# Weight preparation spread over the first batch's transforms and projections, with its stores issued by SyncE

## The chip, the cores and the metric

The kernel runs on 8 cores of one Trainium2 chip. The 32 sequences of the batch are split over the cores, four to a core, and every core runs the same program on its own four; there is no traffic between cores. The metric is the device time of the slowest core, in microseconds (us).

## The reference

One transformer layer on x of shape (32, 2048, 1024). The attention works in the frequency domain: it picks the 64 strongest of 1025 frequencies per head and fills the others with the mean over frequencies.

```python
xn = layernorm(x)
q, k, v = proj(xn, Wq, bq), proj(xn, Wk, bk), proj(xn, Wv, bv)   # 16 heads of 64
q_freq, k_freq, v_freq = rfft(q, axis=2), rfft(k, axis=2), rfft(v, axis=2)
idx = top_k(mean(abs(q_freq), -1), 64)
attn = softmax((q_top.real * k_top.real).sum(-1) / (8 + eps))
out_freq = mean over frequencies of q_freq; out_freq[idx] = attn * v_top.real
attn_out = irfft(out_freq, n=2048) @ Wo + bo
h = silu(xn @ wg.T / 127) * (xn @ wu.T / 127)
out = x + attn_out + h @ wd.T / 127                              # hidden size 3072
```

## The kernel before

The host hands over the weights as float32 (Wq, Wk, Wv, Wo, 1024x1024 each) and int32 (wg, wu, wd). [...] wg and wu are cast where they are used. The other five are cast once, at the start, and written to scratch tensors in HBM (wq_s, wk_s, wv_s, wo_s, wdT_s), from which each of the four sequences reads them. This is the preparation. It goes by chunks of 128x1024: 8 for each attention weight, 24 for wd, 56 in all. The function `prep_one` handles a chunk:
- GpSimd issues the load into one of four buffers, spA to spD (512 KB),
- VectorE (chunks with an even number) or ScalarE (odd) casts it into one half of spE,
- GpSimd issues the store of that half to scratch (256 KB).

Cast and store of a chunk are held back in a list, `prep_pipe`, until three more chunks have been started or `prep_flush` is called.

A small scheduler, `Sched`, writes the program: `em(engine, ...)` appends an operation to the stream of one engine ("t" TensorE, "v" VectorE, "s" ScalarE, "q" SyncE, "g" GpSimd) and works out its semaphore waits. Each engine runs its stream in the order in which the calls were made. Behind each transfer stands a fence: the engine that issued it waits until it has landed before it goes on to its next instruction. So a queue has one transfer in flight.

For each sequence b the phases are, in this order:
- `phase_ln` and `phase_proj(b, 0)`: layer norm, transposes into r1, and the q projection into `sig` (r2): 16 row blocks (tau) of 16 matmuls and 2 for the bias. For b > 0 both are one phase, `phase_ln_proj`.
- `phase_fft(b, 0)`: the transform of q by matmuls with a cosine and a sine matrix, in 8 column blocks (phi). For a block SyncE loads 128 columns of each matrix (512 KB) into one of two slots of `strm`, TensorE runs 32 matmuls with the cosine and 32 with the sine slot, ScalarE evicts the first product and VectorE the second (L608). Then come the energies (L615 to L624), on VectorE with a root on ScalarE. At the end TensorE makes the Nyquist row (L644).
- `prefetch_wbuf(b, 1)`: SyncE loads Wk's scratch into `strm` in eight transfers. Then `phase_proj(b, 1)` for k, `phase_fft(b, 1)` (cosine only, 32 matmuls a block, then two products and reductions, L633 and L636), `prefetch_wbuf(b, 2)`, `phase_proj(b, 2)` for v.
- the choice of frequencies, the v transform, the inverse transform, the output projection, the feed-forward part and the output.

For b = 0 the preparation stands between them: `prep_attn("Wq")` ahead of everything, `prep_attn` for Wk, Wv and Wo after the q projection, `prep_some(12)` (12 chunks of wd) ahead of the k projection and again ahead of the k transform. Each of these calls ends with a flush, so that all its casts stand in VectorE's and ScalarE's streams ahead of what the next phase puts there. TensorE goes on into the next phase until it has no free accumulator (pw0 to pw3 in PSUM) left.

Of the kernel before, what the change touches and what calls it, by code (L numbers as in the profile page):

```python
# [177 lines left out]
def build_program(debug=False):  # L178
# [199 lines left out]
    def prep_one(src_ap, dst_ap, dtk, int32):  # L378
        i = prep_n["i"]
        prep_n["i"] += 1  # L380
        par, ph = i % 4, i % 2
        it = sp4i[par] if int32 else sp4[par]
        em("g", lambda e, it=it, src_ap=src_ap:
           e.dma_start(out=it, in_=src_ap), writes=SP4[par], dma=True)

        def cast_store(i=i, it=it, par=par, ph=ph, dst_ap=dst_ap, dtk=dtk):
            em("v" if i % 2 == 0 else "s", lambda e, it=it, ph=ph, i=i:
               (e.tensor_copy if i % 2 == 0 else e.copy)(spEh[ph], it),
               reads=SP4[par], writes=[f"spE{ph}"])
            em("g", lambda e, ph=ph, dst_ap=dst_ap: e.dma_start(out=dst_ap, in_=spEh[ph]),  # L390
               reads=[f"spE{ph}"], writes=[dtk], dma=True)

        prep_pipe.append(cast_store)
        if len(prep_pipe) > 3:
            prep_pipe.pop(0)()

    def prep_flush():
        while prep_pipe:
            prep_pipe.pop(0)()

    def prep_attn(nm):
        for dc in range(8):
            prep_one(W_ins[nm][dc * 128:(dc + 1) * 128, :],
                     w_scr[nm][dc * 128:(dc + 1) * 128, :], f"scr{nm}", False)
        prep_flush()

    def prep_chunk(idx, src_ap, dst_ap, dtk):
        prep_one(src_ap, dst_ap, dtk, True)
# [62 lines left out]
    def phase_proj(b, si):  # L471
        bias = bias_t[("bq", "bk", "bv")[si]]
        btk = ("bq", "bk", "bv")[si]
        reg = "st"
        wv = wbuf
        for tau in range(16):
            pwi = tau % 4
            stok = gr("r2", tau * 1024, (tau + 1) * 1024)
            for dc in range(8):
                for eta in range(2):  # L480
                    em("t", lambda e, tau=tau, dc=dc, eta=eta, pwi=pwi, wv=wv:
                       e.matmul(pw[pwi][:, eta * 512:(eta + 1) * 512],  # L482
                                xnT[:, dc, tau * 128:(tau + 1) * 128],
                                wv[:, dc, eta * 512:(eta + 1) * 512],
                                start=(dc == 0), stop=False),
                       reads=[f"r1c{tau}"] + gr(reg, dc * 1024, (dc + 1) * 1024),
                       writes=[f"pw{pwi}"], inc=False)
            for eta in range(2):
                em("t", lambda e, eta=eta, pwi=pwi, bias=bias:
                   e.matmul(pw[pwi][:, eta * 512:(eta + 1) * 512], onesrow[0:1, :],  # L490
                            bias[0:1, eta * 512:(eta + 1) * 512], start=False, stop=True),
                   reads=["onesrow", btk], writes=[f"pw{pwi}"], inc=(eta == 1))
            if tau % 2 == 0:
                em("s", lambda e, tau=tau, pwi=pwi: e.copy(sig[:, tau, :], pw[pwi][:, :]),  # L494
                   reads=[f"pw{pwi}"], writes=stok)
            else:
                em("v", lambda e, tau=tau, pwi=pwi: e.tensor_copy(sig[:, tau, :], pw[pwi][:, :]),  # L497
                   reads=[f"pw{pwi}"], writes=stok)
        if debug and b == 0 and si == 0:
            em("g", lambda e: e.dma_start(out=dbg["d_sig"], in_=sig),  # L500
               reads=gr("r2", 0, 16384), dma=True)
# [78 lines left out]
    def phase_fft(b, si):  # L580
# [3 lines left out]
        for phi in range(8):  # L584
            par = phi % 2
            for (nm, mat, kind, dstv, reg, pwbase) in tlist:
                slotv = cosslot[:, par * 16:(par + 1) * 16, :] if kind == 0 else \
                    sinslot4[:, 32 + par * 16:32 + (par + 1) * 16, :]
                slot_tk = gr("st", par * 2048, (par + 1) * 2048) if kind == 0 else \
                    gr("st", 4096 + par * 2048, 4096 + (par + 1) * 2048)  # L590
                qq = "q"
                em(qq, lambda e, mat=mat, phi=phi, slotv=slotv:
                   e.dma_start(out=slotv, in_=mat[:, phi * 128:(phi + 1) * 128]
                               .rearrange("(tau p) c -> p tau c", p=128)),
                   writes=slot_tk, dma=True, tag=f"fftdma{nm}{phi}")
                pwi = pwbase + par
                for tau in range(16):
                    for eta in range(2):
                        em("t", lambda e, slotv=slotv, tau=tau, eta=eta, pwi=pwi:
                           e.matmul(pw[pwi][:, eta * 512:(eta + 1) * 512],  # L600
                                    slotv[:, tau, :],
                                    sig[:, tau, eta * 512:(eta + 1) * 512],
                                    start=(tau == 0), stop=(tau == 15)),
                           reads=slot_tk + gr("r2", tau * 1024, (tau + 1) * 1024),
                           writes=[f"pw{pwi}"], inc=(tau == 15 and eta == 1))
                eng = "s" if kind == 0 else "v"
                em(eng, lambda e, dstv=dstv, phi=phi, pwi=pwi, eng=eng:
                   (e.copy if eng == "s" else e.tensor_copy)(dstv[:, phi, :], pw[pwi][:, :]),  # L608
                   reads=[f"pw{pwi}"], writes=gr(reg, phi * 1024, (phi + 1) * 1024))
            if si == 0:  # L610
                for eta in range(2):
                    sl = slice(eta * 512, (eta + 1) * 512)
                    qtk = gr("r3", phi * 1024 + eta * 512, phi * 1024 + (eta + 1) * 512)
                    itk = gr("r4", phi * 1024 + eta * 512, phi * 1024 + (eta + 1) * 512)
                    em("v", lambda e, phi=phi, sl=sl: e.tensor_mul(tmpA[:], qr_v[:, phi, sl], qr_v[:, phi, sl]),  # L615
                       reads=qtk, writes=["tmpA"])
                    em("v", lambda e, phi=phi, sl=sl: e.tensor_mul(tmpB[:], qi_v[:, phi, sl], qi_v[:, phi, sl]),
                       reads=itk, writes=["tmpB"])
                    em("v", lambda e: e.tensor_add(tmpA[:], tmpA[:], tmpB[:]),
                       reads=["tmpA", "tmpB"], writes=["tmpA"])  # L620
                    em("s", lambda e: e.activation(tmpA[:], tmpA[:], AF.Sqrt),
                       reads=["tmpA"], writes=["tmpA"])
                    em("v", lambda e, phi=phi, eta=eta:
                       e.tensor_reduce(out=e_fh[:, phi, eta * 8:(eta + 1) * 8].unsqueeze(2),  # L624
                                       in_=tmpA[:].rearrange("p (g d) -> p g d", g=8),
                                       axis=AX.X, op=ALU.add),
                       reads=["tmpA"], writes=["e_fh"])
            if si == 1:
                for eta in range(2):
                    sl = slice(eta * 512, (eta + 1) * 512)  # L630
                    qtk = gr("r3", phi * 1024 + eta * 512, phi * 1024 + (eta + 1) * 512)
                    ktk = gr("r5", phi * 1024 + eta * 512, phi * 1024 + (eta + 1) * 512)
                    em("v", lambda e, phi=phi, sl=sl: e.tensor_mul(tmpB[:], qr_v[:, phi, sl], kr_v[:, phi, sl]),  # L633
                       reads=qtk + ktk, writes=["tmpB"])
                    em("v", lambda e, phi=phi, eta=eta:
                       e.tensor_reduce(out=s_fh[:, phi, eta * 8:(eta + 1) * 8].unsqueeze(2),  # L636
                                       in_=tmpB[:].rearrange("p (g d) -> p g d", g=8),
                                       axis=AX.X, op=ALU.add),
                       reads=["tmpB"], writes=["s_fh"])
        nyq_dst, nyq_tk = [(nyq_qr, "nyq_qr"), (nyq_kr, "nyq_kr"), (nyq_vr, "nyq_vr")][si]  # L640
        for tau in range(16):
            for eta in range(2):
# [361 lines left out]
    for b in range(NB):  # L1004
        if b == 0:
# [1 line left out]
            prefetch_wbuf(b, 0)  # L1007
            phase_ln(b)
            phase_proj(b, 0)
            prep_attn("Wk")  # L1010
            prep_attn("Wv")
            prep_attn("Wo")
        else:
            phase_ln_proj(b)
        phase_fft(b, 0)
        prefetch_wbuf(b, 1)
        if b == 0:
            prep_some(12)
        phase_proj(b, 1)
        if b == 0:  # L1020
            prep_some(12)
        phase_fft(b, 1)
        prefetch_wbuf(b, 2)
        phase_proj(b, 2)
        phase_middle_pre(b)
# [81 lines left out]
```

How the kernel before makes its waits and increments, by code:

```python
def build_program(debug=False):  # L178
# [847 lines left out]
        phase_middle_a(b)  # L1026
        phase_fft(b, 2)
        prefetch_wo(b)
        phase_middle_b(b)
        phase_irfft(b)
        phase_wo(b)
        phase_ffn_gu(b, range(0, 24))
        phase_down_final(b)
    fin_q, fin_g, fin_sd = S.cnt["q"], S.cnt["g"], S.cnt["sd"]
    S.emit("q", lambda e: e.wait_ge(semG, fin_g), inc=False)
    S.emit("q", lambda e: e.wait_ge(semSD, fin_sd), inc=False)
    S.emit("g", lambda e: e.wait_ge(semQ, fin_q), inc=False)
    def run_engine(skey, eng):
        for (ekey, (fn, waits, inc, amt, tag)) in S.streams[skey]:
            for (pe, pv) in waits:
                eng.wait_ge(SEMS[pe], pv)
            if fn is None:
                continue
            inst = fn(eng)
            if inc and inst is not None:
                inst.then_inc(SEMS[ekey], amt)
```

## Time and profile before

| | us |
|---|---|
| median of 3 runs | 5788.08 (5786.35 to 5908.65) |
| the profiled execution | 5789.55 |
| its span, slowest core (core 0) | 5788.0 |
| spans of the eight cores | 5763.7 to 5788.0 |
| TensorE matmul busy | 4681.5 (81%) |
| VectorE, ScalarE, GpSimd busy | 1369.3, 837.0, 60.9 |

The profile is of one execution; it also gives the TensorE clock that was granted, as a share of full speed (1.00 is 2.4 GHz, 0.50 is 1.2 GHz), 0.904 as a mean on core 0. The span runs from the first instruction to the last. In the rows PE is TensorE's matmul, PEld its weight load, DVE VectorE, ACT ScalarE, POOL GpSimd, SP SyncE; SPq and POOLq are their transfer queues. A line number such as L600 is that of the kernel before.

### The profile page before, as it was taken

To read this page: it belongs to the slowest core of one execution; us is meant where nothing else is said; L and a number is where in the kernel's file an instruction comes from. 1 tells how busy PE (TensorE), PEld (TensorE's weight loads), DVE (VectorE), ACT (ScalarE), POOL (GpSimd) and SP (SyncE) were. 2 spreads that over 40 slices of the span, in tenths; PEclk is the share of its full clock that TensorE was granted. 3 is DMA by queue.
4 is the path that set the end of the run, shared out by engine and by line. 5 is a ranking of instruction groups with operands and counts; after the bars stand their busy time and mean duration, and the time that the engine had idled before them with its cause. 6 is when DMAs were issued, how large, how long until landed. Compare 5 with 4: busy or idle time off the path is not lost.

```text
span 5788.0 us, 51948 instructions; the slowest of 8 cores (5763.7 to 5788.0 us)
## 1 busy us (share of the span) xinstructions
PE 4681.5 (81%) x20322; PEld 1988.6 (34%) x20720; DVE 1369.3 (24%) x1819; ACT 837.0 (14%) x976; POOL 60.9 (1%) x116
## 2 busy tenths in 40 slices
PE   0716588899875998899894798889986599889989
PEld 0302232344332433244341333234432243324434
DVE  2113132022223322112122323202222242311212
ACT  1111111122001111122101111112200111112210
POOL 0010000000000000000000000000000000000000
PEclk9958798899977999899996899899997799889999
DMA  3233312122431212122342211212243121212234
GB/s 121 62 113 87 89 39 70 62 81 79 128 109 32 67 44 69 41 80 80 97 125 73 55 41 40 73 62 84 74 128 109 37 62 44 73 39 83 76 104 122
DMA packets 570711, 441.87 MB, mean 76 GB/s; under 512 B 276940, under 2 KB 473676, under 8 KB 570472
## 3 DMA queue, kind: packets, MB, share of 16 engines
q1 hardware_dynamic: 548712, 360.92, 22.4%
q0 software_dynamic: 12544, 44.05, 2.4%
q10 hardware_dynamic: 9216, 33.56, 1.4%
q8 instruction: 169, 2.77, 0.2%
q14 instruction: 70, 0.57, 0.0%
HBM read 373.46 MB, written 65.01 MB: 76 GB/s over the span
## 4 chain that ended last, share of the span: by engine, by line
PE 76%; DMA 13%; DVE 6%; issue 4%; ACT 1%; DVEq 0%; POOLq 0%; SPq 0%; ACTq 0%
PE pw L600 14%; PE pw L930 12%; PE pw L939 11%; PE pw L971 11%; PE pw L482 9%; PE pw L840 4%; PE pw L554 4%; PE pw L873 4%; DMA strm<-wq_s 2%; PE pw L490 1%; DMA strm<-wv_s 1%; DMA r<-wdT_s 1%; DMA r<-x 1%; DVE msum L512 1%; PE pw L644 1%
## 5 line engine op out<-in xcount | busy, mean ns | idle before, releaser
L600 PE MATMUL pw<-r,strm 128*128 128x512 bf16 x4012 | 914.7, 389 | 277.8 <-ACT r L608 232.8
L930 PE MATMUL pw<-r,strm 128*128 128x512 bf16 x3012 | 701.1, 383 | 38.9 <-ACT strm L914 35.7
L939 PE MATMUL pw<-r,strm 128*128 128x512 bf16 x3012 | 689.9, 379 | 3.2
L600 PEld LDWEIGHTS pw<-r,strm 128*128 128x128 bf16 x4096 | 407.5, 100 | 783.4 <-issue 323.5
L482 PE MATMUL pw<-strm,r 128*128 128x512 bf16 x2250 | 532.7, 387 | 85.4 <-ACT r L494 56.0
L971 PE MATMUL pw<-r 128*128 128x512 bf16 x1992 | 455.5, 382 | 67.4 <-DMA r<-wdT_s 63.8
L949 DVE TENSOR_TENSOR r<-strm,pw 128x1024 bf16<-128x1024 bf16 x192 | 234.5, 1222 | 1038.7 <-PE pw L939 1038.7
L930 PEld LDWEIGHTS pw<-r,strm 128*128 128x128 bf16 x3072 | 302.9, 99 | 407.7 <-issue 52.6
L939 PEld LDWEIGHTS pw<-r,strm 128*128 128x128 bf16 x3072 | 300.7, 98 | 362.4
L482 PEld LDWEIGHTS pw<-strm,r 128*128 128x128 bf16 x2304 | 215.9, 99 | 393.8 <-issue 165.9
L946 ACT ACTIVATE strm<-pw 128x1024 bf16<-128x1024 f32 x192 | 196.6, 1024 | 1015.5 <-PE pw L930 1015.4
L971 PEld LDWEIGHTS pw<-r 128*128 128x128 bf16 x2048 | 201.7, 99 | 311.5 <-issue 74.8
L554 PE MATMUL pw<-strm,r 128*128 128x512 bf16 x744 | 254.8, 509 | 42.6 <-DMA strm<-wq_s 37.8
L540 PE MATMUL pw<-identb_t,r 128*128 128x128 bf16 x384 | 48.5, 306 | 254.3 <-DVE r L530 254.3
L840 PE MATMUL pw<-r 128*128 128x512 bf16 x1000 | 240.5, 380 | 2.1 <-issue 1.3
L971 PE MATMUL pw<-strm,r 128*128 128x512 bf16 x1016 | 230.4, 379 | 2.1 <-DMA strm<-wdT_s 1.6
L873 PE MATMUL pw<-strm,r 128*128 128x512 bf16 x996 | 228.6, 380 | 2.8 <-issue 1.9
L497 DVE CAST r<-pw 128x1024 bf16<-128x1024 f32 x72 | 88.1, 1224 | 515.9 <-PE pw L490 515.9
L554 PEld LDWEIGHTS pw<-strm,r 128*128 128x128 bf16 x768 | 93.0, 126 | 190.2 <-issue 159.0
L608 ACT CAST r<-pw 128x1024 bf16<-128x1024 f32 x96 | 96.0, 1005 | 430.4 <-PE pw L600 430.4
L453 PE MATMUL pw<-identb_t,r 128*128 128x128 bf16 x128 | 16.2, 305 | 163.3 <-DMA r<-x 100.2
L565 DVE CAST r<-pw 128x1024 bf16<-128x1024 f32 x48 | 58.8, 1225 | 372.9 <-PE pw L562 372.9
(173 smaller groups left out, 2664.1 us busy)
## 6 DMA issues: line engine op xcount, KB each, us to landing
strm<-dft_cos SPq DMA_DIRECT2D x96, 512.0 KB
r<-x SPq DMA_DIRECT2D x64, 512.0 KB
spA<-wg SPq DMA_DIRECT2D x48, 512.0 KB
spC<-wu SPq DMA_DIRECT2D x48, 512.0 KB
spB<-wg SPq DMA_DIRECT2D x48, 512.0 KB
spD<-wu SPq DMA_DIRECT2D x48, 512.0 KB
strm<-dft_sinn SPq DMA_DIRECT2D x32, 512.0 KB
r<-crt SPq DMA_DIRECT2D x8, 2048.0 KB
```

Source lines behind the costliest of these rows:

```text
L482: e.matmul(pw[pwi][:, eta * 512:(eta + 1) * 512], xnT[:, dc, tau * 128:(tau + 1) * 128], wv[:, dc, eta * 512:(eta + 1) * 512], start=(dc = ...
L497: em("v", lambda e, tau=tau, pwi=pwi: e.tensor_copy(sig[:, tau, :], pw[pwi][:, :]), reads=[f"pw{pwi}"], writes=stok)
L554: e.matmul(pw[ppw][:, eta * 512:(eta + 1) * 512], xnT[:, dc, tau * 128:(tau + 1) * 128], wbuf[:, dc, eta * 512:(eta + 1) * 512], start=(dc ...
L600: e.matmul(pw[pwi][:, eta * 512:(eta + 1) * 512], slotv[:, tau, :], sig[:, tau, eta * 512:(eta + 1) * 512], start=(tau == 0), stop=(tau == ...
L608: (e.copy if eng == "s" else e.tensor_copy)(dstv[:, phi, :], pw[pwi][:, :]),
L840: e.matmul(pw[pwi][:, hsl], xre_v[:, phi, chi * 128:(chi + 1) * 128], crci[:, phi, hsl], start=(phi == 0), stop=False),
L873: e.matmul(pw[pwi][:, eta * 512:(eta + 1) * 512], outT(dc)[:, tau * 128:(tau + 1) * 128], wbuf[:, dc, eta * 512:(eta + 1) * 512], start=(d ...
L930: e.matmul(pw[pg][:, tq * 512:(tq + 1) * 512], wgv[:, dc, :], xnT[:, dc, th * 1024 + tq * 512:th * 1024 + (tq + 1) * 512], start=(dc == 0) ...
L939: e.matmul(pw[pu][:, tq * 512:(tq + 1) * 512], wuv[:, dc, :], xnT[:, dc, th * 1024 + tq * 512:th * 1024 + (tq + 1) * 512], start=(dc == 0) ...
L946: e.activation(siluslot[:, 4 + par, :], pw[pg][:, :], AF.Silu, scale=SC),
L949: e.tensor_mul(hT(hc)[:, th * 1024:(th + 1) * 1024], siluslot[:, 4 + par, :], pw[pu][:, :]),
L971: e.matmul(pw[pwi][:, eta * 512:(eta + 1) * 512], hT(hc)[:, tau * 128:(tau + 1) * 128], wdres(hc)[:, eta * 512:(eta + 1) * 512], start=(hc ...
```

## The change

The preparation of Wk, Wv, Wo and wd is no longer done in blocks of its own. Its chunks are put on a list, `prep_pending`, and `prep_service(k)` takes k of them off it at places inside the phases of b = 0: three after each column block of the q transform, two after each of the k transform, one after each row block of the k projection. What is left of `prep_pipe` is flushed after the k transform. All stores of the preparation, Wq's too, move from GpSimd's stream ("g") to SyncE's ("q"). The loads stay on GpSimd.

```diff
@@ prep_one / cast_store
-            em("g", lambda e, ph=ph, dst_ap=dst_ap: e.dma_start(out=dst_ap, in_=spEh[ph]),
+            em("q", lambda e, ph=ph, dst_ap=dst_ap: e.dma_start(out=dst_ap, in_=spEh[ph]),
                reads=[f"spE{ph}"], writes=[dtk], dma=True)
...
+    prep_pending = []
+
+    def prep_service(k):
+        for _ in range(k):
+            if prep_pending:
+                prep_one(*prep_pending.pop(0))
...
+    def prep_attn_pend(nm):
+        for dc in range(8):
+            prep_pending.append((W_ins[nm][dc * 128:(dc + 1) * 128, :],
+                                 w_scr[nm][dc * 128:(dc + 1) * 128, :], f"scr{nm}", False))
@@ phase_proj, at the end of a tau
+            if b == 0 and si == 1:
+                prep_service(1)
@@ phase_fft, at the end of a phi
+            if b == 0:
+                prep_service(3 if si == 0 else 2)
@@ the loop over b
             phase_proj(b, 0)
-            prep_attn("Wk")
-            prep_attn("Wv")
-            prep_attn("Wo")
+            prep_attn_pend("Wk")
+            prep_attn_pend("Wv")
+            prep_attn_pend("Wo")
...
         phase_fft(b, 0)
         prefetch_wbuf(b, 1)
         if b == 0:
-            prep_some(12)
+            prep_pending.extend((src, dst, tk, True) for (src, dst, tk) in ffn_chunks)
         phase_proj(b, 1)
+        phase_fft(b, 1)
         if b == 0:
-            prep_some(12)
-        phase_fft(b, 1)
+            prep_service(99)
+            prep_flush()
         prefetch_wbuf(b, 2)
```

SyncE's stream at the start of the q transform, before. `dft_cos` and `dft_sinn` are the two matrices; two rows are one column block:

```order
L427 DMA r<-x 128x1024 x16
L593 DMA strm<-dft_cos 128x16x128
L593 DMA strm<-dft_sinn 128x16x128
L593 DMA strm<-dft_cos 128x16x128
L593 DMA strm<-dft_sinn 128x16x128
L593 DMA strm<-dft_cos 128x16x128
L593 DMA strm<-dft_sinn 128x16x128
L593 DMA strm<-dft_cos 128x16x128
```

The same place in the changed kernel, where L607 is the former L593 and L390 is the store of a prepared chunk:

```order
L439 DMA r<-x 128x1024 x16
L607 DMA strm<-dft_cos 128x16x128
L607 DMA strm<-dft_sinn 128x16x128
L607 DMA strm<-dft_cos 128x16x128
L607 DMA strm<-dft_sinn 128x16x128
L390 DMA wk_s<-spE 128x1024 x3
L607 DMA strm<-dft_cos 128x16x128
L607 DMA strm<-dft_sinn 128x16x128
L390 DMA wk_s<-spE 128x1024 x3
L607 DMA strm<-dft_cos 128x16x128
```

From column block 2 on, three stores stand ahead of each block's two loads. This holds up to the end of the transform, where three more stand ahead of the Wk preloads.

ScalarE's stream from the end of the q projection on, before. L494 evicts the projection, L388 casts a chunk, L608 evicts the transform, L621 is the root in the energies; ScalarE has 12 of the 24 casts of Wk, Wv and Wo there, of which the first and the last two are shown:

```order
L494 CAST r<-pw 128x1024 x8
L388 CAST spE<-spB 128x1024
...
L388 CAST spE<-spB 128x1024
L388 CAST spE<-spD 128x1024
L608 CAST r<-pw 128x1024
L621 ACTIVATE tmpA<-tmpA 128x512 x2
L608 CAST r<-pw 128x1024
L621 ACTIVATE tmpA<-tmpA 128x512 x2
```

The same place in the changed kernel (L506, L622 and L635 are the former L494, L608 and L621):

```order
L506 CAST r<-pw 128x1024 x8
L622 CAST r<-pw 128x1024
L635 ACTIVATE tmpA<-tmpA 128x512 x2
L622 CAST r<-pw 128x1024
L635 ACTIVATE tmpA<-tmpA 128x512 x2
L388 CAST spE<-spB 128x1024
L622 CAST r<-pw 128x1024
L635 ACTIVATE tmpA<-tmpA 128x512 x2
L388 CAST spE<-spD 128x1024
L388 CAST spE<-spB 128x1024
```

The casts have moved behind the eviction and the roots of their column block, one or two to a block; VectorE's stream is changed in the same way.

SyncE's stream from the k projection to the v projection in the changed kernel; before, these were the eight Wk preloads, the eight cosine loads and the eight Wv preloads and nothing else:

```order
L480 DMA strm<-wk_s 128x1024 x8
L390 DMA wo_s<-spE 128x1024 x3
L390 DMA wdT_s<-spE 128x1024 x13
L607 DMA strm<-dft_cos 128x16x128
L390 DMA wdT_s<-spE 128x1024 x2
L607 DMA strm<-dft_cos 128x16x128
...
L607 DMA strm<-dft_cos 128x16x128 x4
L390 DMA wdT_s<-spE 128x1024 x3
L480 DMA strm<-wv_s 128x1024 x8
```

Two stores stand behind each of the first four cosine loads, and the last three ahead of the Wv preloads. GpSimd's stream keeps only the 56 loads.

## Rows read from the trace of the kernel before

**Rows 1.** Table of stretches of core 0; busy time and instructions by engine, clock, DMA.

```profile
core 0: us, PE busy (x) PEld busy (x) DVE busy (x) ACT busy (x) POOL busy (x), PEclk, DMA share, GB/s
251.60:499.20 247.60, 114.20 (x502) 50.91 (x512) 52.88 (x75) 27.52 (x33) 25.42 (x47) 0.72 0.40 112
499.20:511.70 12.50, 10.98 (x50) 4.28 (x52) 8.09 (x11) 3.83 (x5) 0.00 (x0) 1.00 0.24 81
511.70:632.00 120.30, 63.92 (x266) 24.50 (x270) 13.25 (x14) 14.48 (x15) 12.99 (x24) 0.76 0.24 79
632.00:748.80 116.80, 57.78 (x252) 25.61 (x256) 24.59 (x35) 12.11 (x12) 10.84 (x20) 0.75 0.37 104
748.80:768.70 19.90, 12.34 (x51) 4.04 (x52) 5.18 (x6) 2.01 (x2) 0.00 (x0) 0.86 0.27 80
```

**Rows 2.** Timeline, TensorE: start, us, operation, count, idle time before and releaser.

```profile
251.64 29.28 PE L600 MATMUL pw<-r,strm 128*128 128x512 bf16 x125 [4.98 <-DMA strm<-dft_cos]
413.63 85.45 PE L600 MATMUL pw<-r,strm 128*128 128x512 bf16 x377 [132.71 <-ACT r L608]
...
580.00 6.46 PE L482 MATMUL pw<-strm,r 128*128 128x512 bf16 x16 [56.00 <-ACT r L494]
...
706.43 42.50 PE L600 MATMUL pw<-r,strm 128*128 128x512 bf16 x188 [53.76 <-ACT r L608]
```

**Rows 3.** Chain of waits during the third stall: start, us, what.

```profile
638.17 5.32 DMA spA<-wd
...
653.37 4.34 DMA wdT_s<-spE
...
672.56 3.74 DMA spA<-wd
676.90 2.30 DMA wdT_s<-spE
```

**Rows 4.** Timeline of the head: GpSimd's and SyncE's queues.

```profile
28.75 0.53 POOL L384 DMA_DIRECT2D spA<-Wq  x1 [2.28 <-DMA wq_s<-spE]
33.26 0.55 POOL L390 DMA_DIRECT2D wq_s<-spE  x1 [3.98 <-DMA spA<-Wq]
66.05 24.40 SPq L468 DMA_DIRECT2D strm<-wq_s  x8
```

**Rows 5.** Timeline, VectorE's eviction and last reduction of q column block 6.

```profile
485.37 1.23 DVE L608 CAST r<-pw 128x1024 bf16<-128x1024 f32 x1 [5.38 <-PE pw L600]
...
493.12 0.69 DVE L624 TENSOR_REDUCE e_fh<-tmpA 128x8 f32<-128x512 f32 x1 [0.82 <-ACT tmpA L621]
```

**Rows 6.** SyncE's waits (total, times, longest), then its issues of matrix loads.

```profile
SPq L1043 <- DMA attn_scr<-spE: 114.1, 64, 3.0
...
246.74 0.39 SPq L593 DMA_DIRECT2D strm<-dft_cos  x1
251.35 0.37 SPq L593 DMA_DIRECT2D strm<-dft_sinn  x1
...
262.38 0.37 SPq L593 DMA_DIRECT2D strm<-dft_sinn  x1
```

**Rows 7.** Table of stretches after waits of 5 and 133 us, columns as in rows 1.

```profile
251.60:255.00 3.40, 3.36 (x9) 1.30 (x10) 0.69 (x1) 0.00 (x0) 0.53 (x1) 0.54 0.50 116
...
413.60:417.00 3.40, 3.37 (x9) 1.17 (x9) 2.47 (x4) 0.63 (x1) 0.54 (x1) 0.50 0.23 86
...
420.00:430.00 10.00, 9.95 (x47) 4.53 (x47) 7.07 (x10) 3.34 (x5) 1.07 (x2) 1.00 0.63 168
```

**Rows 8.** Chain of waits at the start of the v projection.

```profile
749.01 2.68 DMA strm<-wv_s
...
762.68 3.96 DMA strm<-wv_s
```

**Rows 9.** Timeline, ScalarE's eviction and last reduction of a k column block.

```profile
714.49 1.01 ACT L608 CAST r<-pw 128x1024 bf16<-128x1024 f32 x1 [7.77 <-PE pw L600]
...
718.05 0.69 DVE L636 TENSOR_REDUCE s_fh<-tmpB 128x8 f32<-128x512 f32 x1
```

## Prediction

> **What bounds the kernel now.** I first read the table of stretches, cut at the stage borders of the first batch [rows 1]. In three of them the granted clock is low and TensorE is busy for about half of the time: the transform of q (247.6 us, 114.2 busy), the k projection (120.3, 63.9 busy) and the k transform (116.8, 57.8 busy). TensorE's own timeline says why [rows 2]: it stands still for 132.71, 56.00 and 53.76 us, each time released by an eviction on ScalarE. These 242.5 us are the whole room of the change, apart from the head of the program. The chain of waits in the last of them [rows 3] holds no arithmetic, only GpSimd's transfers, one behind the other: a weight load of 3.74 us, or 5.32 where SyncE's matrix loads run beside it, then a store. All casts of the preparation stand in VectorE's and ScalarE's program ahead of the evictions, so the evictions wait for GpSimd. In the head, TensorE starts only after Wq has been prepared and read back.
>
> After the k transform the change touches nothing: batches 1 to 3 and the later stages of batch 0 keep their instructions. So I sum five stretches.
>
> **Where the new waits are.** The change takes the casts from in front of the evictions, and it also moves the 56 stores to SyncE. SyncE waits for each transfer before it goes on, and it carries the matrix loads on which TensorE waits. By the order, three stores stand between the matrix loads of one column block and of the next. A store waits for its cast, the cast stands behind the block's own eviction and energies, and these wait for TensorE to end the block. So the load for block 2, which is now issued while block 1 runs, is issued only after block 1 has ended. The double buffer is lost.
>
> **Head.** GpSimd now takes 7.3 us a chunk: a load (28.75 to 33.26, 4.5 us), then a store (0.55 and 2.28 of waiting); SyncE starts to read Wq back at 66.05 [rows 4]. Afterwards GpSimd only loads: without the first store the load of 28.75 goes out at 25.9, and with it four loads of 4.5 us remain, to 43.9; a cast on ScalarE and the last store take 3.5 with their hand-overs: SyncE is free at 47.4. Gain 18.6 us; bounds: loads of 4.3 give 20, loads slowed to 5.8 give 13.
>
> **Transform of q (247.6 us before).** Blocks 0 and 1 have their matrices loaded as now: 29.3 us [rows 2]. Then six gaps, ahead of blocks 2 to 7. One gap is:
> - From TensorE's end of the block to the last energy on VectorE: eviction at 485.37, last reduction ends at 493.81, 8.5 us [rows 5]. The root that releases that reduction ends 0.1 before it starts, so ScalarE is free after 7.7 us. Casts take 0.69 (VectorE) or 1.04. With the hand-over the first store goes out 9.2 us after TensorE's end; bounds 8.9 and 9.4.
> - Three stores. SyncE waits 1.78 us (114.1/64) for a store of this size, plus 0.32 of issue: 2.1 [rows 6]. But three GpSimd loads start at the same time, as these casts free their buffers; beside matrix loads a GpSimd store took 4.34 for 2.30 alone [rows 3]. I take 2.8 each, 8.4; bounds 2.1 and 3.3.
> - The cosine load: 4.9 us from issue to TensorE's start (246.74 to 251.64), from issue to issue 4.6, and then 11.0 for the next two, 5.5 each, beside GpSimd's load [rows 6]. I take 5.4; bounds 4.6 and 6.0, half a microsecond over those two.
>
> Sum 23.0 us; bounds 19.8 and 25.2. The sine load lands under the cosine matmuls. A block is 13.8 us (eviction at 485.37, the next one at the end of the stretch, 499.2) and each gap drops the clock: after waits of 5 and 133 us alike the granted clock is about 0.5 (1.2 GHz) in the stretch right behind them, and from 420 us on it is 1.00 [rows 7]. That cost 29.28 - 27.6 = 1.7 us in one case and 85.45 - 82.8 = 2.65 in the other [rows 2]; I take 2.4, bounds 1.7 and 2.7. Stretch: 29.3 + 6 x (23.0 + 16.2) = 264.5, so **+16.9 us**; bounds -6 and +32. The 132.71 us that go are paid again as six gaps.
>
> **Nyquist row and k projection (12.5 + 120.3 = 132.8 before).** The preloads of Wk stand behind block 7's stores: 9.2 + 8.4, then eight loads at 3.1 (the last six Wv loads, 749.01 to 766.64, take 2.94 each [rows 8], the Wq loads beside GpSimd's 24.40/8 = 3.05 [rows 4]), then 2.1 from the last landing to the end of the first row block: 44.5 us after the transform's end. The seven microseconds of the Nyquist row lie inside. The other 15 row blocks are the old stretch without its stall, 120.3 - 56.0 = 64.3. Total 108.8, **-24.0**; bounds -31 and -15. The sixteen chunks inside cost nothing as long as a GpSimd load takes under 5.26 us: the load for chunk n has to land by the time of its cast, 2 + 12p against 65 us for the last one. GpSimd needs 4.3 to 4.6.
>
> **k transform (116.8 before).** Ahead of the first load stand row block 15's eviction, cast and store: 1.2 + 0.7 + 0.2 + 2.8, then 5.0 for the load: 9.9. Then eight blocks of 6.9 (55.2). Four of them end in a gap: eviction at 714.49, last reduction ends at 718.74 [rows 9], so the second cast is done 5.2 us after TensorE's end and its store goes at 5.4; the first store is hidden under that. 5.4 + 2.8 + 5.4 = 13.6; bounds 12.1 and 16.2. Five cold starts at 2.0. Total 9.9 + 55.2 + 54.4 + 10 = 129.5, **+12.7**; bounds +4 and +27.
>
> **To the end of the v projection's first row block (19.9 before).** The last three casts are emitted behind the Nyquist copy, and Wv's preloads behind their stores: 7.1 + 9.2 + 8 x 2.9 + 2.1 = 41.6, **+21.7**; bounds +17 and +28.
>
> **Sum.** -18.6 + 16.9 - 24.0 + 12.7 + 21.7 = **+8.7 us** on a span of 5788.0 in an execution of 5789.55. That execution lies 1.5 above the median of 5788.08, so I forecast 5797 us. All low ends together give -34, all high ends +59: 5754 and 5847.
>
> **A rule weighed.** Once loads and stores come from two queues, they run beside each other. The row shows part of the price: 5.32 for a load that takes 3.74 alone [rows 3]. The Trainium skill, "DMA: Bandwidth & Descriptors", section "Issuing engines are not separate DMA queues", says that transfers started by different engines run on the same 16 DMA engines and interleave, so that issuing from several saves only the sequencer's time. By that alone the head would gain nothing and the sum would be +27; by the row half of a transfer overlaps, and I keep the 18.6.
>
> **The rivals.**
> 1. *The preparation is hidden.* If SyncE's stores held no matrix load back, the three stalls would go with their cold starts: 242.5 + 7 + 18.6 = 268 us, 5520. For it: the casts are 0.7 to 1.0 us and fit anywhere. Against it: the order on SyncE, and that the energies end 8.5 us after TensorE has run out. 5 in 100.
> 2. *Slower: the transfers share their engines fully.* In each of the six gaps three GpSimd loads of 3.74 (11.2 us) stretch what SyncE moves by their full time instead of by the 2.6 charged: 6 x 8.6 = 52. In the k transform's four gaps two loads, 7.5 instead of 1.2: 25. The head gains nothing: 19. Sum +104, 5893. It decides where a cosine load beside a GpSimd load takes over 8 us. Against it: two in a row took 5.5 each [rows 6]. The rule named above is this one's ground. 4 in 100.
> 3. *The clock stays down.* If the bursts between gaps ran at 1.2 GHz throughout, each of six would cost 13.8 - 2.4 = 11.4 more and each of five 4.9: 93 us, 5890. It needs a clock near 0.5 beyond the first 5 us of a burst; rows 7 show 1.00 by then after any wait. 4 in 100.
> 4. *GpSimd starves the k projection.* GpSimd's loads for these chunks run beside VectorE's evictions and casts. If a load took 6.8 us, chunk 44 would be late by 19 us: 5816, inside my range. 5 in 100. The Trainium skill, "SBUF — State Buffer", section "SBUF: two separate sides", has such a rule: in some of its modes VectorE keeps GpSimd from writing descriptors. No row that I read shows a load kept back so.
>
> **How the numbers follow.** The forecast holds 80 in 100, with 2 for what I have not thought of. A measurement of this kernel can tell about 2% from no change: under 5672 or over 5904. Only rival 1 is faster by that much, 5 in 100. Rivals 2 and 3 reach it only on top of my high ends, or together: 4 in 100. Within 2%: 91 in 100. The range takes in the bounds and part of the way to rivals 2 and 3: 5750 to 5855.
>
> **What would show it.** Right: in the q transform TensorE waits six times for strm<-dft_cos, about 23 us each, and no longer for ScalarE; four such waits of about 14 us follow in the k transform; the first row blocks of the k and v projections are spread over their preloads; SyncE waits some 9 us for casts once per block. The stretch from TensorE's start of the q transform to the end of the v projection's first row block is 517 us before and should be about 544. Wrong: matrix loads issued before the block before them has ended, gaps under 15 us, or a first matmul of the kernel that does not come 18 us earlier.

## The result, and the profile after

The changed kernel is 0.23% slower: the ratio to the kernel before is 1.0023, 95% interval 1.0016 to 1.0031. On 5788 us that is +13 us, and the interval runs from +9 to +18. The forecast was +8.7, just under the interval's lower end, and no change by the 2% bound, which holds. The fastest runs are 5797.45 and 5786.35 us, 11 apart. Over 32 runs of each kernel the medians are 5865.61 (changed) and 5896.16 (before); both contain executions in which the cores of one die or of both were granted a lower clock, and the ratio leaves these out. The absolute range of the forecast does not hold: 5865.61 lies outside 5750 to 5855.

The profile below is of run after_again, the changed kernel once more (core 6, the slowest, with a span of 5802.7 us). What was expected of it:

> The changed kernel once more, for a profile of an undisturbed execution. If my account of the five stretches is complete, the span is 7 to 9 us above that of before: head -18, q transform +20, Nyquist row and k projection -24, k transform +13, to the end of the v projection's first row block +19, and nothing behind it. If something later in the program has changed as well, the stretch behind it (5019 us before) is longer by more than 2 us. The six waits of TensorE for the cosine load in the q transform are 21 to 26 us each, the four in the k transform 12 to 14 us.

It gave 1.0045, interval 1.0016 to 1.0075. Its span is 14.7 us above that of before, where 7 to 9 had been expected, so this expectation was missed; the table shows in which stretches. First the table of stretches, cut at the same borders of the program as [rows 1], with the head and the rest of the program added:

```profile
83.60:234.90 151.30, 82.50 (x410) 38.35 (x417) 48.38 (x98) 44.42 (x69) 0.00 (x0) 1.00 0.18 53
234.90:508.50 273.60, 124.06 (x502) 52.65 (x512) 51.01 (x72) 25.54 (x31) 9.54 (x18) 0.73 0.30 81
508.50:615.20 106.70, 78.31 (x315) 28.12 (x320) 22.86 (x27) 19.85 (x21) 8.48 (x16) 0.84 0.45 137
615.20:748.80 133.60, 66.28 (x251) 27.33 (x256) 23.52 (x34) 10.86 (x11) 5.30 (x10) 0.72 0.35 93
748.80:788.40 39.60, 15.75 (x51) 3.89 (x52) 5.78 (x7) 4.01 (x4) 0.00 (x0) 0.64 0.24 73
788.40:5802.70 5014.30, 4338.09 (x18797) 1840.30 (x19166) 1207.88 (x1564) 724.86 (x832) 0.00 (x0) 0.92 0.26 74
```

Set against the forecast, stretch by stretch. The first columns compare the slowest core of either execution (core 0 before, core 6 after). The last one is the mean change over all eight cores, cut at the same events of each core:

| stretch | before | after | change | forecast | mean of eight cores |
|---|---|---|---|---|---|
| start to TensorE's q transform | 251.6 | 234.9 | -16.7 | -18.6 | -14.7 |
| q transform | 247.6 | 273.6 | +26.0 | +16.9 | +20.2 |
| Nyquist row and k projection | 132.8 | 106.7 | -26.1 | -24.0 | -26.4 |
| k transform | 116.8 | 133.6 | +16.8 | +12.7 | +13.8 |
| to the end of the v projection's first row block | 19.9 | 39.6 | +19.7 | +21.7 | +20.7 |
| the rest | 5019.3 | 5014.3 | -5.0 | 0 | +0.6 |

Nothing behind the preparation became slower. The 5 us of the last row are a difference between two cores and two executions (the cores of either one lie 24 and 27 us apart): over all cores the rest is the same to 0.6 us. The expectation's condition for a further cause, over 2 us longer, is not met.

TensorE's timeline in the q transform shows what has taken the place of the one stall of 132.71 us [rows 2]. One row is a column block, but for the first, which is two, and for one block that takes two rows (370.22 and 374.02). The number in brackets is the wait ahead of the row:

```profile
234.90 29.24 PE L614 MATMUL pw<-r,strm 128*128 128x512 bf16 x125 [4.77 <-DMA strm<-dft_cos]
289.74 15.31 PE L614 MATMUL pw<-r,strm 128*128 128x512 bf16 x63 [25.60 <-DMA strm<-dft_cos]
328.70 16.30 PE L614 MATMUL pw<-r,strm 128*128 128x512 bf16 x63 [23.65 <-DMA strm<-dft_cos]
370.22 3.57 PE L614 MATMUL pw<-r,strm 128*128 128x512 bf16 x8 [25.22 <-DMA strm<-dft_cos]
374.02 12.23 PE L614 MATMUL pw<-r,strm 128*128 128x512 bf16 x54 [0.22 <-issue]
411.65 15.80 PE L614 MATMUL pw<-r,strm 128*128 128x512 bf16 x63 [25.40 <-DMA strm<-dft_cos]
453.23 15.49 PE L614 MATMUL pw<-r,strm 128*128 128x512 bf16 x63 [25.78 <-DMA strm<-dft_cos]
491.91 16.61 PE L614 MATMUL pw<-r,strm 128*128 128x512 bf16 x63 [23.20 <-DMA strm<-dft_cos]
```

Six waits of 23.2 to 25.8 us, 148.9 in all, all for the cosine matrix and none for ScalarE. The mean is 24.8 on this core; over the eight cores these means go from 22.2 to 24.8, 23.6 together. The chain of waits through the second gap names its parts. TensorE ends at 305.07; the lines left out are VectorE's products, sums and reductions and ScalarE's roots for the two halves, with short pieces between them:

```profile
299.06 6.00 PE pw L614 x27
...
305.16 0.06 DVE r L622
...
312.71 1.04 ACT spE L388
...
313.82 2.15 DMA wk_s<-spE
...
316.10 3.57 DMA wk_s<-spE
...
319.79 3.02 DMA wk_s<-spE
...
322.87 5.70 DMA strm<-dft_cos
```

From TensorE's end to the first store it is 8.75 us (forecast 9.2), the three stores take 9.05 (8.4), and from the issue of the cosine load to TensorE's start at 328.70 it is 5.83 (5.4). The first store is hardly shared and takes 2.15, as SyncE's stores did alone [rows 6]. The next two and the load run beside GpSimd's loads, which start at 314.30 and 319.60, and take 3.57, 3.02 and 5.70. This is one of the two shorter gaps. The means of the six are 9.05, 9.6 and 6.15 us: in four of them the third store takes 4.5 to 5.0.

The clock behind the same gap, and later in the same block:

```profile
328.70:332.10 3.40, 3.40 (x9) 1.17 (x10) 0.00 (x0) 0.00 (x0) 0.00 (x0) 0.50 0.82 201
335.00:345.00 10.00, 9.95 (x46) 4.31 (x45) 0.00 (x0) 1.01 (x1) 0.00 (x0) 1.00 0.00 0
```

Behind each of the six gaps the first 3.4 us have a granted clock of 0.50 to 0.59, and the later part of each block has 1.00.

### The profile page after: what moved, and what is told of

It reads as the page before. It is cut to its first block, busy times and chain, and to the rows that moved or that the text cites. A ratio compares the mean times of both kernels' runs of the same rounds, so it can differ in the third digit from the quotient of the medians.

```text
span 6390.3 us, 52338 instructions; the slowest of 8 cores (5862.2 to 6390.3 us)
## 1 busy us (share of the span) xinstructions
PE 5349.7 (84%) x20720; PEld 2125.2 (33%) x20720; DVE 1367.4 (21%) x1819; ACT 838.7 (13%) x976; POOL 30.9 (0%) x60
## 4 chain that ended last, share of the span: by engine, by line
PE 80%; DMA 10%; DVE 6%; issue 3%; ACT 1%; DVEq 0%; SPq 0%; ACTq 0%; POOLq 0%
PE pw L614 16%; PE pw L946 12%; PE pw L955 12%; PE pw L987 12%; PE pw L494 9%; PE pw L856 4%; PE pw L889 4%; PE pw L568 4%; DMA strm<-wq_s 1%; DMA strm<-dft_cos 1%; PE pw L502 1%; DMA r<-x 1%; DMA strm<-wv_s 1%; PE pw L660 1%; DMA r<-wdT_s 1%
## 5 line engine op out<-in xcount | busy, mean ns | idle before, releaser
L614 PE MATMUL pw<-r,strm 128*128 128x512 bf16 x4096 | 1071.3, 433 | 277.5 <-DMA strm<-dft_cos 238.2
L946 PE MATMUL pw<-r,strm 128*128 128x512 bf16 x3072 | 807.7, 424 | 36.1 <-ACT strm L930 36.1
L955 PE MATMUL pw<-r,strm 128*128 128x512 bf16 x3072 | 802.8, 422 | 0.0
L614 PEld LDWEIGHTS pw<-r,strm 128*128 128x128 bf16 x4096 | 441.5, 108 | 905.5 <-issue 787.3
L494 PE MATMUL pw<-strm,r 128*128 128x512 bf16 x2304 | 596.7, 416 | 62.9 <-DMA strm<-wv_s 38.0
L987 PE MATMUL pw<-r 128*128 128x512 bf16 x2048 | 530.0, 425 | 57.5 <-DMA r<-wdT_s 57.5
L946 PEld LDWEIGHTS pw<-r,strm 128*128 128x128 bf16 x3072 | 326.4, 106 | 485.4 <-issue 391.3
L955 PEld LDWEIGHTS pw<-r,strm 128*128 128x128 bf16 x3072 | 325.6, 106 | 444.3 <-issue 351.4
L494 PEld LDWEIGHTS pw<-strm,r 128*128 128x128 bf16 x2304 | 225.7, 104 | 423.8 <-issue 311.3
L987 PEld LDWEIGHTS pw<-r 128*128 128x128 bf16 x2048 | 218.1, 107 | 359.1 <-issue 299.7
L568 PE MATMUL pw<-strm,r 128*128 128x512 bf16 x768 | 269.0, 520 | 42.3 <-DMA strm<-wq_s 42.3
L856 PE MATMUL pw<-r 128*128 128x512 bf16 x1024 | 275.6, 418 | 0.0
L987 PE MATMUL pw<-strm,r 128*128 128x512 bf16 x1024 | 267.8, 422 | 3.2 <-DMA strm<-wdT_s 3.2
L889 PE MATMUL pw<-strm,r 128*128 128x512 bf16 x1024 | 268.1, 422 | 0.0
L554 PE MATMUL pw<-identb_t,r 128*128 128x128 bf16 x384 | 48.5, 306 | 254.2 <-DVE r L544 254.2
L509 DVE CAST r<-pw 128x1024 bf16<-128x1024 f32 x72 | 88.2, 1225 | 618.7 <-PE pw L502 618.7
L622 ACT CAST r<-pw 128x1024 bf16<-128x1024 f32 x96 | 96.6, 1010 | 748.1 <-PE pw L614 748.1
L568 PEld LDWEIGHTS pw<-strm,r 128*128 128x128 bf16 x768 | 94.2, 128 | 196.8 <-issue 180.3
L987 PEld LDWEIGHTS pw<-strm,r 128*128 128x128 bf16 x1024 | 108.3, 106 | 152.2 <-issue 122.1
L889 PEld LDWEIGHTS pw<-strm,r 128*128 128x128 bf16 x1024 | 102.3, 105 | 160.5 <-issue 134.1
```

Source lines behind the costliest of these rows:

```text
L494: e.matmul(pw[pwi][:, eta * 512:(eta + 1) * 512], xnT[:, dc, tau * 128:(tau + 1) * 128], wv[:, dc, eta * 512:(eta + 1) * 512], start=(dc = ...
L568: e.matmul(pw[ppw][:, eta * 512:(eta + 1) * 512], xnT[:, dc, tau * 128:(tau + 1) * 128], wbuf[:, dc, eta * 512:(eta + 1) * 512], start=(dc ...
L614: e.matmul(pw[pwi][:, eta * 512:(eta + 1) * 512], slotv[:, tau, :], sig[:, tau, eta * 512:(eta + 1) * 512], start=(tau == 0), stop=(tau == ...
L856: e.matmul(pw[pwi][:, hsl], xre_v[:, phi, chi * 128:(chi + 1) * 128], crci[:, phi, hsl], start=(phi == 0), stop=False),
L889: e.matmul(pw[pwi][:, eta * 512:(eta + 1) * 512], outT(dc)[:, tau * 128:(tau + 1) * 128], wbuf[:, dc, eta * 512:(eta + 1) * 512], start=(d ...
L946: e.matmul(pw[pg][:, tq * 512:(tq + 1) * 512], wgv[:, dc, :], xnT[:, dc, th * 1024 + tq * 512:th * 1024 + (tq + 1) * 512], start=(dc == 0) ...
```

## Experiments

Each was run beside the kernel before on the same chip. The ratios are to that kernel; microseconds are the ratio's distance from 1 times 5788.

**One half of the change: the stores on SyncE, the preparation left in its blocks.**

```diff
-            em("g", lambda e, ph=ph, dst_ap=dst_ap: e.dma_start(out=dst_ap, in_=spEh[ph]),
+            em("q", lambda e, ph=ph, dst_ap=dst_ap: e.dma_start(out=dst_ap, in_=spEh[ph]),
```

> The kernel before with one half of the change: all 56 stores go out from SyncE, the preparation stays in its three blocks. Queue-order theory: loads and stores overlap, a chunk costs 4.5 us instead of 7.3, and no matrix load stands between stores of the same block. Head -18, q transform -41 (the 20 chunks that remain take 92 us, but the first two column blocks no longer run beside them), first block of wd -28, second -13: about -100 us against before, bounds -70 and -120. Rival, transfers share their 16 engines so that overlap buys little: less than -40 us in all. If the stores on SyncE were bad in themselves, it would be slower than before.

Measured: 0.9880 (0.9851 to 0.9908), -69 us. The direction is the queue-order theory's, and the size is 1 us short of its lower bound of 70. Its terms were too good. GpSimd's loads, shown here on its own queue, come 4.5 us apart, then 4.8 to 5.6:

```profile
234.87 0.53 POOL L384 DMA_DIRECT2D spA<-Wk  x1 [171.50 <-DVE spE L388]
239.40 0.53 POOL L384 DMA_DIRECT2D spB<-Wk  x1 [4.00 <-DMA spA<-Wk]
244.39 1.01 POOL L384 DMA_DIRECT2D spC<-Wk  x1 [4.46 <-DMA spB<-Wk]
249.79 1.00 POOL L384 DMA_DIRECT2D spD<-Wk  x1 [4.39 <-DMA spC<-Wk]
...
331.56 0.53 POOL L384 DMA_DIRECT2D spD<-Wo  x1 [4.50 <-DMA spC<-Wo]
336.68 0.53 POOL L384 DMA_DIRECT2D spA<-wd  x1 [4.59 <-DMA spD<-Wo]
```

From 234.87 to 336.68 there are twenty, 5.09 us each instead of the 4.5 that I had taken from loads without stores beside them. That makes the first stall 116.24 us where I had 98, and the stall in the k projection 32.17 where I had 28; the k transform became 8 us shorter, not 13. A chunk still costs 5.1 instead of 7.3 us: overlap buys about 2.2 of the store's 2.8. By the Trainium skill, "DMA: Bandwidth & Descriptors", section "Issuing engines are not separate DMA queues", transfers of all engines interleave on the same 16 DMA engines and a second issuing engine saves only sequencer time. The measurement agrees with the first half, since both kinds of transfer got slower (SyncE waited 4.1 us for each of Wv's stores, 1.8 alone in rows 6), and not with the second: a chunk became 2.2 us shorter in a program whose queues wait for each transfer.

**The other half: the preparation spread out, the stores left on GpSimd.** The edit is the reverse of the one above, made in the changed kernel.

> The other half alone: the preparation is spread over the phases as in the changed kernel, the stores stay on GpSimd. Queue-order theory: SyncE's matrix loads are never held back, and GpSimd's one-at-a-time transfers set the pace instead, 7.3 us and more a chunk: q transform about 180 us (before 260 with the Nyquist row), k projection about as before, k transform -20: about -90 us against before, bounds -40 and -150. Rival, the casts between eviction and energies cost the time wherever the stores go: same or slower than before, with TensorE waiting in the q transform as often as in the changed kernel.

Measured: 0.9805 (0.9763 to 0.9847), -113 us. TensorE's waits in the q transform now name the evictions, and they are few:

```profile
253.02 71.09 PE L614 MATMUL pw<-r,strm 128*128 128x512 bf16 x313 [4.86 <-DMA strm<-dft_cos]
324.75 13.97 PE L614 MATMUL pw<-r,strm 128*128 128x512 bf16 x63 [0.63 <-ACT r L622]
340.28 7.07 PE L614 MATMUL pw<-r,strm 128*128 128x512 bf16 x31 [1.56 <-ACT r L622]
348.87 7.07 PE L614 MATMUL pw<-r,strm 128*128 128x512 bf16 x32 [1.53 <-DVE r L622]
371.36 16.40 PE L614 MATMUL pw<-r,strm 128*128 128x512 bf16 x63 [15.42 <-ACT r L622]
410.74 8.58 PE L660 MATMUL pw<-r,altcol_t 128*1 128x512 bf16 x32 [22.99 <-DVE r L622]
```

Five column blocks run through: their matrices are loaded ahead, and no cast holds their evictions back. Then GpSimd's pace shows through the casts. The k projection, with GpSimd's one-at-a-time transfers, waits 0.5 to 5.2 us ahead of many row blocks. The total lies inside the bounds, but two terms were off and made up for each other: the k projection became some 25 us shorter, where I had no change, and the k transform 1 us, where I had 20. So the casts' new place is worth more than 100 us by itself. Each half of the change gains, 69 and 113 us; together they lose 13. Only with both does a store that waits for the end of a column block stand on SyncE ahead of the next matrix load.

**The two together, with the matrix loads put ahead of the stores.** The same transfers on the same queue, in another order:

```diff
-        for phi in range(8):
+        def fft_loads(phi):
             par = phi % 2
...
-                qq = "q"
-                em(qq, lambda e, mat=mat, phi=phi, slotv=slotv:
+                em("q", lambda e, mat=mat, phi=phi, slotv=slotv:
...
+        fft_loads(0)
+        for phi in range(8):
+            par = phi % 2
+            if phi < 7:
+                fft_loads(phi + 1)
...
```

(`fft_loads(phi)` issues the matrix loads of one column block; the matmuls, evictions and chunks of the block follow as before.)

> The changed kernel with one difference: in each transform SyncE issues the matrix loads of column block phi+1 before the stores that follow block phi. Same transfers, same queue, same casts. Queue-order theory: only every second block waits, some 9 us in the q transform (three waits) and 7 us in the k transform (two waits): q transform 145 us instead of 265, k transform about 45 less, so -160 us against the changed kernel and about -150 against before, bounds -110 and -190. Rival, contention of the transfers or the cold clock make the gaps: the number of transfers in flight is the same or higher, so the gaps stay near 20 us and the time within 40 us of the changed kernel.

Measured: 0.9766 (0.9738 to 0.9795), -135 us, 149 below the changed kernel where 160 had been expected. TensorE in the q transform:

```profile
234.98 42.90 PE L624 MATMUL pw<-r,strm 128*128 128x512 bf16 x192 [4.83 <-DMA strm<-dft_cos]
286.81 16.65 PE L624 MATMUL pw<-r,strm 128*128 128x512 bf16 x64 [8.93 <-ACT spE L388]
308.02 16.29 PE L624 MATMUL pw<-r,strm 128*128 128x512 bf16 x64 [4.56 <-DMA strm<-dft_cos]
330.89 16.80 PE L624 MATMUL pw<-r,strm 128*128 128x512 bf16 x64 [6.58 <-DMA strm<-dft_cos]
350.84 15.37 PE L624 MATMUL pw<-r,strm 128*128 128x512 bf16 x64 [3.16 <-DMA strm<-dft_cos]
371.19 15.43 PE L624 MATMUL pw<-r,strm 128*128 128x512 bf16 x64 [4.98 <-DMA strm<-dft_cos]
```

The gaps are 28.2 us instead of 148.9. The first names a cast on ScalarE, but what came last was the cosine load, by the chain of waits at that place:

```profile
281.94 4.52 DMA strm<-dft_cos
```

The pattern that I had expected, three waits of 9 us and none between, came only once; then SyncE itself is the limit, since three stores and two loads, one at a time, fill each block. Nothing but the order was changed here, with the same transfers on the same two queues; so the order made the gaps, not contention.

**The stores on ScalarE.**

```diff
-            em("q", lambda e, ph=ph, dst_ap=dst_ap: e.dma_start(out=dst_ap, in_=spEh[ph]),
+            em("sd", lambda e, ph=ph, dst_ap=dst_ap: e.dma_start(out=dst_ap, in_=spEh[ph]),
```

("sd" is ScalarE's stream with a semaphore of its own, which the kernel uses for its output.)

> The changed kernel with the stores issued by ScalarE instead of SyncE; the place of every cast is that of the changed kernel. Queue-order theory: SyncE's matrix loads run two blocks ahead again; ScalarE now waits for its three stores before it evicts the next cosine product, so a column block of the q transform takes eviction 1.0, energies 7.2, cast 0.7 and three stores of 3.0, 18 us instead of 40: q transform 140 us, k transform 69, stall of the k projection gone: about -225 us against before, bounds -190 and -250. TensorE's waits name ScalarE, not the cosine load. Rival, contention of the transfers: their number in flight is that of the changed kernel or more, so the gaps stay near 20 us.

Measured: 0.9657 (0.9629 to 0.9685), -199 us, inside the bounds. The waits name ScalarE, as expected, and they are short:

```profile
236.57 70.71 PE L614 MATMUL pw<-r,strm 128*128 128x512 bf16 x320 [4.64 <-DMA strm<-dft_cos]
309.46 13.97 PE L614 MATMUL pw<-r,strm 128*128 128x512 bf16 x64 [2.18 <-ACT r L622]
332.59 16.92 PE L614 MATMUL pw<-r,strm 128*128 128x512 bf16 x64 [9.16 <-ACT r L622]
353.36 16.78 PE L614 MATMUL pw<-r,strm 128*128 128x512 bf16 x64 [3.84 <-ACT r L622]
383.21 8.62 PE L660 MATMUL pw<-r,altcol_t 128*1 128x512 bf16 x32 [13.07 <-DVE r L622]
...
414.59 6.53 PE L494 MATMUL pw<-strm,r 128*128 128x512 bf16 x16 [10.48 <-ACT nyq_qr L665]
```

The q transform from its start to the start of the Nyquist row is 146.6 us, 140 expected, and the k transform 79 to 85 without and with its first wait, 69 expected. The wait of 10.48 in the k projection is one that I had not counted: the copy of the Nyquist row stands behind ScalarE's stores of column block 7.

**The chunks handled ahead of the energies.** In the changed kernel the call moves up a few lines, to between the evictions and the energies:

```diff
+            if b == 0:
+                prep_service(3 if si == 0 else 2)
             if si == 0:
...
-            if b == 0:
-                prep_service(3 if si == 0 else 2)
```

> The changed kernel with one line moved: the chunks of a column block are handled right after its evictions, ahead of the energies. The gap is a chain (eviction, energies, cast, three stores, cosine load), so without the energies' 7.2 us each of the six gaps of the q transform falls from 24.8 to 15 to 18 us; in the k transform the first store hides the two products, so nothing changes there: -50 us against the changed kernel, bounds -35 and -62. If the gaps were set by how fast the transfers go and not by when the stores are issued, they would stay above 22 us.

Measured: 0.9916 (0.9887 to 0.9946), -49 us against before, so 62 below the changed kernel, at the edge of the bounds. The six gaps:

```profile
279.91 16.01 PE L614 MATMUL pw<-r,strm 128*128 128x512 bf16 x64 [17.82 <-DMA strm<-dft_cos]
309.29 16.68 PE L614 MATMUL pw<-r,strm 128*128 128x512 bf16 x64 [13.36 <-DMA strm<-dft_cos]
343.53 16.62 PE L614 MATMUL pw<-r,strm 128*128 128x512 bf16 x64 [17.56 <-DMA strm<-dft_cos]
373.77 16.86 PE L614 MATMUL pw<-r,strm 128*128 128x512 bf16 x64 [13.61 <-DMA strm<-dft_cos]
409.58 16.03 PE L614 MATMUL pw<-r,strm 128*128 128x512 bf16 x64 [18.95 <-DMA strm<-dft_cos]
441.51 15.43 PE L614 MATMUL pw<-r,strm 128*128 128x512 bf16 x64 [15.90 <-DMA strm<-dft_cos]
```

Their mean is 16.2 instead of 24.8 us. In the first of them the first store goes out 2.0 us behind TensorE's end, 7 earlier than the 9.05 of the changed kernel. The gaps alternate with the order of the three casts: where ScalarE has the first one it can be done before the sine product ends, and only two stores are left in the gap. The last gap has a GpSimd load in its chain too. The four gaps inside the k transform stayed as they were (53.3 us together, 53.6 in the changed kernel). The gap is a chain that starts when TensorE stops, and a link taken out shortens it.

**Wq's stores alone on SyncE.**

```diff
-            em("g", lambda e, ph=ph, dst_ap=dst_ap: e.dma_start(out=dst_ap, in_=spEh[ph]),
+            em("q" if dtk == "scrWq" else "g", lambda e, ph=ph, dst_ap=dst_ap: e.dma_start(out=dst_ap, in_=spEh[ph]),
```

> The kernel before with Wq's eight stores alone on SyncE. TensorE's first matmul comes 17 us earlier (83 instead of 100 us) and everything behind it keeps its length: -17 us against before, bounds -13 and -20. If loads and stores that run beside each other shared their engines fully, it would gain nothing.

Measured: 0.9976 (0.9948 to 1.0004), -14 us by its middle, but the interval takes in no change. The profile is plain about the head itself. This is TensorE's first matmul on the slowest core, core 1; before it was at 99.00 us on that core and at 100.21 on core 0. Over the eight cores its mean start goes from 98.7 to 80.9, 17.8 us earlier:

```profile
81.83 1.01 PE L453 MATMUL pw<-identb_t,r 128*128 128x128 bf16 x8 [81.83 <-DMA r<-x]
```

**The preparation in the projections only.** If the order on SyncE is what costs, the chunks belong where SyncE has nothing to load: one after each row block of the q, k and v projections, none in the transforms.

```diff
-            if b == 0 and si == 1:
+            if b == 0:
                 prep_service(1)
...
-            if b == 0:
-                prep_service(3 if si == 0 else 2)
...
         phase_proj(b, 2)
+        if b == 0:
+            prep_flush()
```

(The list is filled ahead of the q projection; the flush behind the k transform is gone.)

> Stores on SyncE as in the changed kernel, but no preparation inside the transforms: one chunk after each row block of all three projections, 48 chunks in 48 row blocks, the last three stores flushed behind the v projection. SyncE has no matrix load to issue during a projection. Queue-order theory: all three stalls and their cold starts go (242.5 + 7), the head gives 17, each projection's last store delays the next matrix load by 5 us, the flush costs 5: about -245 us against before, bounds -215 and -262. If instead VectorE, ScalarE or the shared transfers could not take the work beside matmuls, TensorE would wait in the projections for evictions, and the gain would stay under 150 us.

Measured: 0.9594 (0.9557 to 0.9632), -235 us, 5546.93 us in its fastest run. It beats both kernels, and TensorE waits for no eviction in the projections. What is left of the waits, ahead of the q transform and of the k transform:

```profile
241.70 112.61 PE L614 MATMUL pw<-r,strm 128*128 128x512 bf16 x502 [11.54 <-DMA strm<-dft_cos]
...
439.87 57.26 PE L614 MATMUL pw<-r,strm 128*128 128x512 bf16 x251 [11.52 <-DMA strm<-dft_cos]
```

Both transforms run through. The 11.5 us are the last row block's cast and store and the first cosine load, 5 of which were there before. Behind the v projection the flush adds a wait of 15.06 us, for ScalarE's copy of the energies, where I had allowed 5.

## Why the prediction was right or wrong

- **"The order on SyncE holds the matrix loads back."** Right, and shown: with the same transfers in another order the 148.9 us of gaps fall to 28.2 (loads_ahead); with the stores on another queue or the chunks in another phase they go or change their releaser (act_queue, in_projections, place_only).
- **The gap's parts.** Right in kind. 23.0 us forecast, 24.8 measured on core 6 and 23.6 over the eight cores; the means are inside the bounds of 19.8 to 25.2, single gaps reach 26.8 (core 2). The energies' part is shown by casts_first. The steps that were too small are, as means of core 6, the three stores (9.6 for 8.4) and the cosine load (6.15 for 5.4). Both ran beside GpSimd's loads.
- **"Transform of q, +16.9."** The largest miss on the slowest core: +26.0, inside its bounds. Six gaps of 1.8 us more make 10.8, and the cold bursts give 1.7 back (below). Part of it is the choice of the core: the mean of eight is +20.2.
- **"Nyquist row and k projection, -24.0"** and **"to the end of the v projection's first row block, +21.7":** -26.1 and +19.7. GpSimd kept up in the k projection: its loads were issued 4.3 to 5.1 us apart for most of it, under the 5.26 at which they would have held TensorE back. One interval of 6.7 us (from 601.13) came so late that no row block waited for it.
- **"k transform, +12.7":** +16.8. The first matmul waits 13.56 us behind the k projection where I had 9.9: SyncE was still two stores behind when the projection ended, and I had put only the last one ahead of the load. This is the longest on any core; the mean of eight is 11.2. The four gaps behind it are 13.80, 14.32, 13.40 and 12.04, for 13.6.
- **"Head, -18.6":** -16.7 to the start of the q transform, and only -14.7 over the eight cores, which makes it the largest miss of the means. Its step "four loads of 4.5 us remain" failed: beside the stores the four took 20.6 us (25.72 to 46.34), and SyncE began to read Wq back at 51.74, not at 47.4; the reading itself was 2.3 us shorter than before. The sign of error that the prediction names, a first matmul that does not come 18 us earlier, did appear: 83.62 for 100.21, 16.6 earlier. It tells of this term's size; the account of the gaps does not rest on it.
- **The whole stretch** from the start of the q transform to the end of the v projection's first row block was to be about 544 us. It is 553.5 on core 6, of which the q transform has 9.1 too many.
- **An addition.** The low ends of the five terms add up to -36, not to -34; the range given does not turn on it.
- **The rivals.** The hidden preparation (5520) did not come, though in_projections comes near it. Full sharing of the DMA engines is refuted by queue_only, which would have gained less than 40 us by it and gained 69. The clock came back in every burst (1.00 in the later part of each): the blocks behind a gap take 15.3 to 16.6 us, 1.5 to 2.8 over 13.8 and 2.1 as a mean, where 2.4 had been charged. GpSimd did not starve the projection. One interval between loads came near the 6.8 us of that rival, too late to hold a row block, and no run separates what made it.
- **The absolute range.** This is where the forecast failed. The step is "that execution lies 1.5 above the median of 5788.08, so I forecast 5797 us": it took the median of three runs for a level that comes again, and it put the spread of the kernel's own runs at nothing. Over 32 runs the kernel before, unchanged, has a median of 5896.16, outside my range as well; its runs go from 5786.35 to 6584.71 us, those of the changed kernel from 5797.45 to 6615.16, and none of these lies within 54 us of its median of 5865.61. The mechanism had no part in this miss, and the change, +13 for +8.7, only a few microseconds. That the fastest run, 5797.45, is where the sum put the median is chance. A range for an absolute time would have had to take in that spread; one in the three runs shown, 5908.65, already lay outside mine.

## What to carry to other kernels

A queue that waits for each transfer is part of the program order. Before work is put on it, look at what it carries next and for whom: a store that waits for the end of a stage, put ahead of the load for the next stage, undoes a double buffer without touching it. Two edits that each gain can lose together when they meet on one queue, so try them apart. Side work belongs in the phases in which the queue it needs has nothing urgent: here the projections, at -4.1%, against +0.2% for the same chunks put mostly in the transforms (32 of 48). The other way is a queue that carries no loads for the next stage: ScalarE's, at -3.4%.

## What the hardware showed beyond what I expected

Two queues overlap for most of a transfer but not all of it: a 512 KB load takes 4.5 us from issue to issue alone and 5.09 beside 256 KB stores (queue_only); a store from SyncE takes 2.1 to 2.4 alone and 2.8 to 5.0 beside a load (the six gaps of after_again). I had charged 2.8 for the store and nothing for GpSimd's load.
